# Gate and up projections by seven block products instead of eight, from the third chunk on

## The diff under test

For chunks 2 to 7 (counted from 0) gate and up of a tile are treated as one product of 2x2 blocks: gate and up weights, two halves of the inner dimension, two halves of the tokens (even and odd batches). It is formed from seven block products over sums of weight blocks and sums of activation blocks, each of 4 matmuls with 256 columns (2 blocks of the inner dimension, high and low). Two tiles go together in a slot, with tile 6 alone, so that there are 6 slots in a chunk. GpSimd forms four weight sums for each half tile in chunk 1, VectorE tests whether they are exact in the short format, and ScalarE's queue stores them in DRAM (`prep`). In every later chunk the seven weight blocks of each slot are loaded from there, into the place of the gate and up weights. Within a slot ScalarE copies the first product into another PSUM bank and the partial sums to SBUF; VectorE adds them to the up products. The mix of the next chunk moves ahead of the last slot, and its four blocks are combined into seven operands, each split into high and low. Down, the adapter stage and the quantised stage keep their matmuls. Chunks 0 and 1 keep the old gate and up, and the mix writes the tokens in the new order. The diff is cut to its core.

```diff
+    SUMS_AT = {2: (0, 1, 2), 3: (8, 9), 4: (10, 11), 5: (12, 13), 6: (14, 15, 16), 7: (17, 18, 19), 8: (20, 21)}
+    SUMS_IN_H = (3, 4, 5, 6, 7)
...
+    SLOTS = ((0, 1), (2, 3), (4, 5), (6,), (7, 8), (9, 10))
+    PROD = 7
...
+        prep = nc.dram_tensor("prep", (P, TILES, PROD, W), F32).ap()
...
+        y11s, y21s, y22s, y12_11 = (halves(h[:, n, :]) for n in range(4))
+        y12s = y22_12 = halves(w_stage[:, 3, :])
+        y_t2, y_t4 = y11s, y22_12
+        Y_BLOCKS = ((y11s, 0, 0), (y12s, 0, 1), (y22s, 1, 1), (y21s, 1, 0))
+        Y_OPERAND = (y11s, y22_12, y_t2, y21s, y12_11, y22s, y_t4)
+        Y_ORDER = (0, 1, 3, 2, 4, 5, 6)
...
+            def load_part(s, first):
+                tiles, p = SLOTS[s], 4 * (s % 2) + (not first)
+                xs = slice(0, FIRST_PART) if first else slice(FIRST_PART, PROD)
+                n = (xs.stop - xs.start) * W
+                sp.dma_start(ffn0[:, p:p + 2 * len(tiles) - 1:2, 0:2, :].bitcast(F32)
+                             .rearrange("p j w d -> p j (w d)")[:, :, 0:n],
+                             prep[:, tiles[0]:tiles[-1] + 1, xs, :].rearrange("p j x t -> p j (x t)")
+                             ).then_inc((first_part_in if first else rest_in)[s % 2], 16)
+            def reload(c, s, first):
+                sp.wait_ge(seven_done, seven(c, s, FIRST_PART if first else PROD))
+                load_part((s + 2) % len(SLOTS), first)
...
+            def product(c, s, x, psum, exact, first, last):
+                for j in range(len(SLOTS[s])):
+                    for k in range(2):
+                        for part in range(2):
+                            w, y = fast_weight(s, x, j, k), fast_y(x, part)[:, k * W:(k + 1) * W]
+                            mm = pe.matmul(psum[:, j * W:(j + 1) * W], w if exact else w.bitcast(F32),
+                                           y if exact else y.bitcast(F32),
+                                           start=first and j == 0 and k == 0 and part == 0,
+                                           stop=last and k == 1 and part == 1, skip_group_check=True)
+                mm.then_inc(seven_done, 1)
+            def slot(c, s, exact, fill, last=False):
+                p0, p_sum, p_up = bank[P0_BANK], bank[SUM_BANK], bank[UP_BANK]
+                def ready(x):
+                    if s == 0:
+                        pe.wait_ge(fast_y_lo_done, pieces(PROD, c, Y_ORDER.index(x) + 1))
+                pe.wait_ge(first_part_in[s % 2], loads(c, s))
+                ready(0)
+                if s == 0:
+                    pe.wait_ge(silu_done, silus(c, s, 0))
+                    pe.wait_ge(y_kept, pieces(4, c, 4))
+                elif s == 2:
+                    pe.wait_ge(xa_masked, c)
+                elif s == MIX_SLOT + 1 and not last:
+                    pe.wait_ge(y_kept, pieces(4, c + 1, 2))
+                else:
+                    pe.wait_ge(silu_done, silus(c, s, -1))
+                product(c, s, 0, p0, exact, True, False)
+                ready(1)
+                if s == 2:
+                    pe.wait_ge(h_out, (c - 1) * KD + 3)
+                elif s == MIX_SLOT + 1 and not last:
+                    pe.wait_ge(y_kept, pieces(4, c + 1, 4))
+                else:
+                    pe.wait_ge(hid_done, hids(c, s, -1))
+                product(c, s, 1, p_up, exact, True, False)
+                fill(0)
+                ready(2)
+                pe.wait_ge(part_kept, kept(c, s, 1))
+                product(c, s, 2, p_sum, exact, False, False)
+                product(c, s, 3, p0, exact, False, True)
+                fill(1)
+                ready(4)
+                pe.wait_ge(rest_in[s % 2], loads(c, s))
+                pe.wait_ge(part_kept, kept(c, s, 2))
+                product(c, s, 4, p_sum, exact, False, False)
+                fill(2)
+                ready(5)
+                pe.wait_ge(part_kept, kept(c, s, 3))
+                product(c, s, 5, p_sum, exact, False, True)
+                fill(3)
+                ready(6)
+                pe.wait_ge(hid_done, hids(c, s, 1))
+                product(c, s, 6, p_up, exact, False, True)
+                fill(4)
...
+                slot(c, 0, exact, downs(c - 1, [(i, m) for m in range(KD) for i in SLOTS[5]], (0, 2, 2, 2, 2)))
+                slot(c, 1, exact, downs(c, by_tile(SLOTS[0]), (0, 1, 3, 3, 1)))
+                pe.wait_ge(silu_done, silus(c, 1, 1))
+                adapter_down(c - 1, FAST_XA)
+                h_base(0, bank[FAST_H[0]][:], every)
+                pe.wait_ge(silu_done, silus(c, 1, 2))
+                h_base(1, bank[FAST_H[1]][:], every)
+                h_adapt(c - 1, 0, bank[FAST_H[0]])
+                h_adapt(c - 1, 1, bank[FAST_H[1]])
+                pe.wait_ge(hid_done, hids(c, 1, 3))
+                h_tile(c - 1, 2, FAST_H)
+                pe.wait_ge(h_out, (c - 1) * KD + 1)
+                h_tile(c - 1, 3, FAST_H)
+                slot(c, 2, exact, downs(c, by_tile(SLOTS[1]), (0, 1, 2, 2, 1)))
+                slot(c, 3, exact, downs(c, by_tile(SLOTS[1])[6:] + by_tile(SLOTS[2]), (0, 2, 2, 3, 3)))
+                slot(c, 4, exact, with_ffn(downs(c, by_tile(SLOTS[3]), (0, 0, 0, 0, 3), not last)))
                 if not last:
+                    mix(FAST_MIX_FIRST)
+                down_one(c, SLOTS[3][0], KD - 1, exact)
+                late = downs(c, by_tile(SLOTS[4]), (0, 0, 2, 2, 4) if last else (2, 1, 2, 2, 1))
+                slot(c, 5, exact, late, last)
...
+                    pe.wait_ge(w_lo_done, KD + 2)
+                    chunk(1, exact)
+                    pe.wait_ge(flag_all_done, 1)
+                    if not exact:
+                        fast_chunks(False)
...
+            def keep_sums(half):
+                act.wait_ge(half_summed, 4 * (half + 1))
+                tile, k = half // 2, half % 2
+                to = prep[:, tile, 2:PROD - 1, :].rearrange("p (f x) t -> p f (x t)", f=2)
+                act.dma_start(to[:, :, k * W:(k + 1) * W], half_sums(half).rearrange("p (f x) t -> p f (x t)", f=2)
+                              ).then_inc(sums_kept[SUM_HOMES[half]], 16)
...
+            def keep_p0(c, s, last=False):
+                act.wait_ge(seven_done, seven(c, s, 1))
+                if s == 0:
+                    act.wait_ge(silu_done, silus(c, s, 0))
+                    act.wait_ge(y_kept, pieces(4, c, 4))
+                elif s == 2:
+                    act.wait_ge(h_out, (c - 1) * KD + 2)
+                elif s == MIX_SLOT + 1 and not last:
+                    act.wait_ge(y_kept, pieces(4, c + 1, 4))
+                else:
+                    act.wait_ge(silu_done, silus(c, s, 0))
+                act.activation(bank[SUM_BANK][:, width(s)], bank[P0_BANK][:, width(s)], ACT.Copy).then_inc(part_kept, 1)
+            def keep_sum(c, s, half):
+                act.wait_ge(seven_done, seven(c, s, 3 if half == 0 else 5))
+                act.wait_ge(hid_done, hids(c, s, 0))
+                act.activation(parts[half][:, width(s)], bank[SUM_BANK][:, width(s)], ACT.Copy).then_inc(part_kept, 1)
+            def fast_silu(c, s, half):
+                act.wait_ge(seven_done, seven(c, s, 4 if half == 0 else 6))
+                act.wait_ge(hid_lo_done, c * TILES + SLOTS[s][0])
+                for j, i in enumerate(SLOTS[s]):
+                    cols = slice(j * W, (j + 1) * W)
+                    mm = act.activation(gates[half][:, cols], bank[P0_BANK if half == 0 else SUM_BANK][:, cols],
+                                        ACT.Silu, scale=gs[:, i:i + 1])
+                mm.then_inc(silu_done, 1)
...
+            def up_sum(c, s, half):
+                if half:
+                    dve.wait_ge(part_kept, kept(c, s, 3))
+                    dve.wait_ge(seven_done, seven(c, s, 2))
+                else:
+                    dve.wait_ge(seven_done, seven(c, s, PROD))
+                dve.tensor_tensor(parts[half][:, width(s)], bank[UP_BANK][:, width(s)], parts[half][:, width(s)], ALU.add
+                                  ).then_inc(hid_done, 1)
...
+            def y_sum(c, e, naive):
+                if e == 0:
+                    dve.wait_ge(q_done, 2 * (c - 1))
+                    dve.wait_ge(y_kept, pieces(4, c, 2))
+                    dve.tensor_tensor(y12_11, y12s, y11s, ALU.subtract).then_inc(y_sum_done, 1)
+                elif e == 1:
+                    dve.wait_ge(y_kept, pieces(4, c, 3))
+                    dve.wait_ge(y_sum_done, pieces(4, c, 1))
+                    dve.tensor_tensor(y22_12, y22s, y12s, ALU.subtract).then_inc(y_sum_done, 1)
+                elif e == 2:
+                    dve.wait_ge(y_kept, pieces(4, c, 3))
+                    dve.wait_ge(y_sum_done, pieces(4, c, 1))
+                    dve.wait_ge(fast_y_lo_done, pieces(PROD, c, 1))
+                    dve.tensor_tensor(y_t2, y22s, y12_11, ALU.subtract).then_inc(y_sum_done, 1)
+                else:
+                    dve.wait_ge(y_kept, pieces(4, c, 4))
```

(157 more changed lines are left out.)

515 lines of the change are left out of this document (445 added, 70 removed).

## What the kernel has to compute

```python
w = weights[conditions]
y = jnp.einsum('bct,bcd->bdt', x, w)
...
g = jnp.einsum('th,ih->ti', xf, gate_w) * gate_s
u = jnp.einsum('th,ih->ti', xf, up_w) * up_s
hdn = jax.nn.silu(g) * u
out = jnp.einsum('ti,hi->th', hdn, down_w) * down_s
...
x = x + L0_ffn(L0_cond(x))
x = x + L1_ffn(L1_cond(x))        # 512 to 512 with a low-rank adapter of each batch; quantised 512 to 512
```

## Baseline

| What | Before |
|---|---|
| Median of 3 runs | 666.49 us (666.46 to 666.99) |
| Profiled execution, own time | 666.74 us |
| Its span from the first to the last instruction | 664.9 us |
| TensorE busy | 653.4 us, 98% |
| VectorE busy | 371.0 us, 56% |
| ScalarE busy | 205.9 us, 31% |
| GpSimd busy | 21.8 us, 3% |
| Moved by DMA | 51.80 MB, mean 78 GB/s |
| Granted TensorE clock, mean | 0.997 |

### One profiled run, no edit

How to read it: one execution, slowest core, us unless ns; L and a number is a source line. 1 busy time by engine, 2 the same in 40 slices (tenths; PEclk the granted TensorE clock), 3 DMA queues, 4 the chain that set the end, 5 groups by cost and what they waited for, 6 DMA issues and landing times.

```text
span 664.9 us, 11203 instructions
## 1 busy us (share of the span) xinstructions
PE 653.4 (98%) x3980; PEld 532.3 (80%) x3980; DVE 371.0 (56%) x483; ACT 205.9 (31%) x319; POOL 21.8 (3%) x35
## 2 busy tenths in 40 slices
PE   7999999999999999999999999999999999999996
PEld 4888888788887888878888788877888788887874
DVE  3877746826177261863628545384634746268366
ACT  3663332224221242223322133222422124222251
POOL 2100001000010000100001000100001000010000
PEclk8999999999999999999999999999999999999999
DMA  7695543422045120550105410153202430034202
GB/s 256 210 329 162 82 101 49 96 80 72 0 59 118 44 71 0 71 149 5 66 11 72 138 63 8 24 71 126 67 4 36 75 111 0 1 48 95 80 2 64
DMA packets 94411, 51.80 MB, mean 78 GB/s; under 512 B 75282, under 2 KB 78370, under 8 KB 94130
## 3 DMA queue, kind: packets, MB, share of 16 engines
q1 hardware_dynamic: 93826, 50.55, 31.0%
q10 hardware_dynamic: 464, 0.85, 0.5%
q0 software_dynamic: 96, 0.05, 0.0%
HBM read 41.73 MB, written 9.70 MB: 77 GB/s over the span
## 4 chain that ended last, share of the span: by engine, by line
PE 97%; SPq 1%; DVE 1%; DMA 1%; ACT 0%; issue 0%; DVEq 0%
PE banks L476 48%; PE accs L476 24%; PE banks L527 4%; PE banks L528 4%; PE banks L529 4%; PE banks L567 4%; PE banks L441 2%; PE banks L539 2%; PE banks L559 1%; PE banks L558 1%; PE banks L703 1%; PE banks L502 1%; PE accs L703 0%; DMA mixw<-mix_w 0%; PE banks L698 0%
## 5 line engine op out<-in xcount | busy, mean ns | idle before, releaser
L476 PE MATMUL banks<-y_hi,ffn 128*128 128x512 f32 x696 | 272.3, 391 | 0.0
L476 PE MATMUL banks<-y_lo,ffn 128*128 128x512 f32 x696 | 270.9, 389 | 0.0
L476 PEld LDWEIGHTS banks<-y_hi,ffn 128*128 128x128 f32 x696 | 130.7, 188 | 27.9 <-issue 0.4
L476 PEld LDWEIGHTS banks<-y_lo,ffn 128*128 128x128 f32 x696 | 130.7, 188 | 26.9
L476 PE MATMUL accs<-hid_hi,ffn 128*128 128x512 f32 x352 | 137.8, 392 | 0.0
L476 PE MATMUL accs<-hid_lo,ffn 128*128 128x512 f32 x352 | 137.0, 389 | 0.0
L906 DVE SCALAR_TENSOR_TENSOR hid<-banks,vecs,gated 128x512 f32<-128x512 f32 x88 | 65.1, 740 | 91.4 <-PE banks L476 91.2
L805 ACT ACTIVATE hid_hi<-hid 128x512 fp32r<-128x512 f32 x88 | 55.6, 632 | 181.7 <-DVE hid L906 160.7
L796 ACT ACTIVATE gated<-banks,vecs 128x512 f32<-128x512 f32 x88 | 60.4, 687 | 131.3 <-PE banks L476 130.9
L912 DVE TENSOR_TENSOR hid_lo<-hid,hid_hi 128x512 fp32r<-128x512 f32 x88 | 60.9, 692 | 66.8 <-ACT hid_hi L805 66.8
L476 PEld LDWEIGHTS accs<-hid_hi,ffn 128*128 128x128 f32 x352 | 66.1, 188 | 14.0
(11 more groups left out here) (138 smaller groups left out, 526.8 us busy)
## 6 DMA issues: line engine op xcount, KB each, us to landing
xc<-x_cols SPq DMA_DIRECT2D x32, 256.0 KB, 3.7
b_own<-b_split SPq DMA_DIRECT2D x128, 64.0 KB, 2.3
out<-xc SPq DMA_DIRECT2D x32, 256.0 KB, 2.1
xr<-x_rows SPq DMA_DIRECT2D x7, 1024.0 KB, 5.5
a_own<-a_split SPq DMA_DIRECT2D x64, 64.0 KB, 2.5
xc<-ffn_w SPq DMA_DIRECT2D x4, 768.0 KB, 4.6
w_stage<-ffn_w SPq DMA_DIRECT2D x3, 768.0 KB, 5.2
h<-ffn_w SPq DMA_DIRECT2D x3, 768.0 KB, 4.9
```

What stands on the lines that cost most here:

```text
L476: mm = pe.matmul(psum, lhs[k][exact], part if exact else part.bitcast(F32), start=first and k == 0 and part is hi[k], stop=last and k == n ...
```

## Measured

Change in run time: +3.1%.

The kernel went from 666.48 us to 687.2 us (median of 4 runs, 686.12 to 688.48), a ratio of 1.031 with a 95% interval of 1.0289 to 1.033. The profiled span grew from 664.9 to 684.8 us.

A forecast was written before the change was run, and what follows sets the result against it. TensorE was taken to bound the loop. A product gain of 18 us less 9.5 us (waits 6, test and branch 2, end chain 1.5) left 8.5 us: from 666.48 to a predicted 657.5 us, range 649 to 669.

The forecast's parts named there:

- a test and a branch: Ahead of chunk 2, the test of the weight sums and the branch were to cost 2 us.
- the average loads of VectorE and ScalarE: In the loop, VectorE was estimated busy for 55 of 77 us and ScalarE for 40, fitting on average.
- weight reloads of the later chunks: Reloading seven blocks a tile adds 10 MB a chunk, some 130 GB/s beside 62; large pieces should keep up.
- The gain of the products: Gate and up fall from 3.62 to 3.34 us a tile; 66 tiles in six chunks save 18 us.
- The waits in the loop: Slots wait inside for VectorE and ScalarE copies, most in a chunk's last: 1 us a chunk, 6 us in all.
- The longer chain at the end: Behind the last slot, a longer chain was to cost 1.5 us.
- The strongest way to the other side: Reloads queue behind small adapter loads, or ordered copies stop TensorE over 3 us each chunk: 672 us; no separate chance.

## Review

### Why the prediction was wrong

The forecast was a gain of 8.5 us; the kernel lost 20.7 us (687.2 for 666.5). Chunk 1, the one in which the weights are prepared, lost 19.8 us, and the six chunks behind it gained 0.3 us instead of 8.5. (The forecast's own sum gives 658.0 us, not the 657.5 that it names.)

**Main cause: making the weight sums in chunk 1.** The prediction charged nothing for it beyond 2 us for a test and a branch, and gave no reason; the average loads of VectorE and ScalarE that it reckoned are those of the later chunks, and GpSimd is not in it. The 19.8 us are two parts that add up. With the sums, their tests and all waits on them left out, the kernel took 676.06 us instead of 687.2: 11.1 us. With the two DRAM to DRAM copies moved as well, to SyncE's queue and behind the small adapter loads, it took 667.24 us: 8.8 us more. Together that is the whole loss of chunk 1.

How the sums cost so much is read from the trace, and it is a matter of order more than of load. ScalarE's queue held stores that waited for the sums, with the SiLUs behind them (it stood for 11.40 us); VectorE's held tests of the sums, with the gated products behind them (4.71 us), and then worked off what had piled up while TensorE waited 1.83 and 4.09 us for its results. Freeing ScalarE alone brought 1.4 us, since VectorE waited for the same thing; VectorE was not freed alone. GpSimd was late because it stood for 6 us ahead of its first sum and for 7.8 us between the all-reduce and the next sum, with nothing to wait for in the trace; what it does in that time was not tested.

The Trainium skill, GPSIMD Engine Reference (section 4.1, Engine selection), gives elementwise operations on a tile to VectorE, which it holds about twice as fast for two inputs, and its section 8, Key points, says that GpSimd shares its SBUF interfaces with VectorE where an instruction of that one has two SBUF inputs. No run here shows the first, as no sum was made on VectorE. The trace agrees with the second: a sum of 128x128 took 0.46 us alone and 1.44 us beside VectorE's two-input scaling, and VectorE's split of the hidden values took 0.86 to 0.98 us in that stretch instead of 0.69.

**The early copies.** The prediction looked at the weight reloads of the later chunks and saw that large pieces keep up; they did, TensorE never waited for one. It passed over the 4.3 MB copied in chunk 0 from DRAM to DRAM. Beside them the landing of a store was waited for 10.0 us instead of 4.5, and behind it came a chain of small adapter loads that had no slack: their last was issued at 93.42 us instead of 86.17, and TensorE stood for 7 us. With the copies moved behind these loads, and the sums left out, that wait was 4.1 us, the last load was issued at 85.16, and the stall was gone. No run moves the copies in this way with the sums kept in.

**The gain of the products was sized rightly.** A step of 0.119 us for 256 columns and 0.226 us for 512, so 3.0 us for a chunk and 18 us in all: eight matmuls of 256 columns in a row took 0.95 us after the change, 0.119 each. The Trainium skill, TensorE: Matmul & The Clock Gate (section "Wait — 56ns, not 53.3ns?"), has a fixed part in every matmul, about 2.5 ns over the columns' own time, 215.7 ns at 512. The measured steps here are longer, 226 ns and 119 ns, and it is they that count, but they agree in form: half the columns cost more than half.

**The waits in the loop were undersized.** The prediction took 1 us for a chunk. Of the 3.0 us saved, 0.46 remained, so 2.5 us went. The trace shows where in a steady chunk: 1.24 us in the slot of one tile, where the products are half as long and ScalarE's copy stood behind a SiLU that waited for VectorE; about 0.5 us just ahead of the mix, where down waits for a sum on VectorE; about 0.3 us at the first product of the short slot; 0.5 us from down, now 0.232 us for a matmul instead of 0.226 between products (88 x 0.006). The prediction expected the worst of it in the last slot of a chunk, where the operands are made; it lay in the shortest one. With two lines of ScalarE's order swapped there, the kernel took 681.44 us, 5.8 us less, close to 1 us for each of the six chunks; the other three terms no run tests.

**The longer chain at the end** was taken at 1.5 us, and the trace shows two waits there, 1.3 us for the low part of a hidden tile and 0.6 us behind it. Six chunks at 0.46 us give 2.8 us, less 1.9 us for these two waits 0.9, and the trace shows 0.3 us of gain for all that lies behind chunk 1. Of the 0.6 us between, 0.34 us is a wait for ScalarE's copy of the first product in chunk 2; the rest stays open. The test and branch, taken at 2 us, showed no stall of TensorE of their own; the products of chunk 2 followed at once.

The strongest way to the other side was put at 672 us with reloads behind small loads, or copies that stop TensorE by over 3 us in each chunk. Neither happened. The loss came from the one chunk that it did not look at.

### What to carry to other kernels

Work that is put "beside" a full engine is priced by the queues it sits in, not by the busy shares: a store or test of a helper's result that stands in an in-order queue ahead of work TensorE needs can put the helper on the critical path. When a one-time preparation is added, look at that stretch by itself, at the loads with no slack in it, and at each engine's first start. And when long pieces are cut into shorter ones, look for the shortest piece: what hid behind 0.95 us of matmuls does not hide behind half of it.

### What the hardware showed that was not expected

- GpSimd stood for 7.78 us between the end of an all-reduce and its next elementwise sum, and for about 6 us ahead of the first sum of all; its sums follow one another without such gaps. What fills the time stays open.
- Small stores behind two DRAM to DRAM copies, 4.3 MB together, in one queue held their issuing engine: four took 11.14 us to issue on ScalarE and made it late for its own computing. In the run where SyncE issued the copies, its next load took 7.69 us to issue, and cost nothing.
- TensorE came back from 7 us of idleness at half the full clock: from 93 to 99 us, the end of the stall and the first matmuls behind it, the granted clock was 0.50, and 16 matmuls of 256 columns led to the next in 3.25 us instead of 1.91. This stall cost more than its own length. Behind the stall of 2.77 us the granted clock was 1.00.
